# Attention and first message stage of a four-layer graph network: bias products, the last carry, and the destination side moved

## The edit

In attention, `project` issues its two bias products ahead of the wait for the turned `z`, and in the last chunk two additions to x and the edge product of the chunk before move behind the carry. In the first message stage, VectorE takes the whole destination side (center, spread, finish), the bias and the residual sum of the chunk before ahead of the wait for the gathered rows; ScalarE's square and root of the source side move behind `bring("n", 2 * c + 1)`.

```diff
--- before.py
+++ after.py
@@ -743,14 +743,19 @@
                 values(c)
                 if more:
                     dst_scores(c + 1)
-                add_x1("n", 2 * c + 1)
+                if more:
+                    add_x1("n", 2 * c + 1)
                 sums(c)
-                if c:
+                if more and c:
                     add_x1("e", c - 1)
                 nc.vector.tensor_tensor(hd[:, c % 2], hd[:, c % 2], bc_feat(own_weight), ALU.mult)
                 dve.wait_ge(kept, c + 1)
                 nm.chain(dve, c, keep[:])
+                if not more:
+                    add_x1("n", 2 * c + 1)
                 divide(c)
+                if not more:
+                    add_x1("e", c - 1)
             add_x1("e", EC - 1)
 
         @block.scalar
@@ -814,11 +819,12 @@
 
             def project(kind, k):
                 n = job[kind, k]
-                pe.wait_ge(turned_sb, n)
                 if n > 2:
                     pe.wait_ge(x_added, n - 2)
                 for lo, hi in ((0, 512), (512, Q * P)):
                     nc.tensor.matmul(pW[:, n % 2, lo:hi], one[:], brow[:, 0:hi - lo], start=True, stop=False)
+                pe.wait_ge(turned_sb, n)
+                for lo, hi in ((0, 512), (512, Q * P)):
                     for q in range(lo // P, hi // P):
                         last = nc.tensor.matmul(pW[:, n % 2, q * P:(q + 1) * P], tsb[:, n % 2, q * P:(q + 1) * P], g.w0[:],
                                                 start=False, stop=(q == hi // P - 1))
@@ -839,9 +845,9 @@
                 if c:
                     pe.wait_ge(kept, c)
                 nc.tensor.matmul(prow, cum[:, C - 1:C].to_broadcast([P, K1]), g.ident[:], start=True, stop=True).then_inc(cum_rowed, 1)
-                if c:
-                    project("e", c - 1)
                 if more:
+                    if c:
+                        project("e", c - 1)
                     quads("n", 2 * c + 2)
                 pe.wait_ge(kept, c + 1)
                 nm.turn(pe, c, run[:, :, C - 1])
@@ -849,6 +855,8 @@
                 if more:
                     project("n", 2 * c + 2)
                     quads("n", 2 * c + 3)
+                else:
+                    project("e", c - 1)
             quads("e", EC - 1)
             project("e", EC - 1)
 
@@ -1011,19 +1019,19 @@
             dve.drain()
             for c in range(EC):
                 x = g.xd[:, part(c), :]
+                n1 = w.center(dve, x)
+                w.spread(dve, n1)
+                if c:
+                    dve.wait_ge(filled, at(use["turn", "hd", c - 1], 1))
+                w.finish(dve, n1, hd[:]).then_inc(h_ready, 1)
+                bias(x)
+                if c:
+                    add_r("e", c - 1)
                 dve.wait_ge(rows[c % 2], GAT * (c // 2 + 1))
                 n0 = w.center(dve, ring[:, c % 2])
-                n1 = w.center(dve, x)
                 dve.drain().then_inc(ring_free, 1)
                 w.spread(dve, n0)
-                w.spread(dve, n1)
-                bias(x)
-                if c:
-                    add_r("e", c - 1)
                 w.finish(dve, n0, swap(hs))
-                if c:
-                    dve.wait_ge(filled, at(use["turn", "hd", c - 1], 1))
-                w.finish(dve, n1, hd[:]).then_inc(h_ready, 1)
                 dve.wait_ge(masked, c + 1)
                 dve.drain()
                 nc.vector.tensor_tensor_scan(flat(run), flat(mask), flat(hs), 0.0, ALU.mult, ALU.add)
@@ -1086,17 +1094,16 @@
                     bring("n", 0)
                     hidden("n", 0)
                 w.square(act)
-                w.square(act)
+                w.root(act)
                 if c:
                     keep_g("e", c - 1)
-                w.root(act)
-                w.root(act)
-                if c:
                     bring("n", 2 * c)
                     hidden("n", 2 * c)
                 keep_g("n", 2 * c)
                 bring("hd", c)
                 bring("n", 2 * c + 1)
+                w.square(act)
+                w.root(act)
                 more = 2 * c + 2 < NC
                 if more:
                     w.square(act)
```

More of the change, by code:

```diff
@@ L1013, in _ @@
                 x = g.xd[:, part(c), :]
-                dve.wait_ge(rows[c % 2], GAT * (c // 2 + 1))
-                n0 = w.center(dve, ring[:, c % 2])
                 n1 = w.center(dve, x)
-                dve.drain().then_inc(ring_free, 1)
-                w.spread(dve, n0)
                 w.spread(dve, n1)
+                if c:
+                    dve.wait_ge(filled, at(use["turn", "hd", c - 1], 1))
+                w.finish(dve, n1, hd[:]).then_inc(h_ready, 1)
                 bias(x)
@@ L1022, in _ @@
                     add_r("e", c - 1)
+                dve.wait_ge(rows[c % 2], GAT * (c // 2 + 1))
+                n0 = w.center(dve, ring[:, c % 2])
+                dve.drain().then_inc(ring_free, 1)
+                w.spread(dve, n0)
                 w.finish(dve, n0, swap(hs))
-                if c:
-                    dve.wait_ge(filled, at(use["turn", "hd", c - 1], 1))
-                w.finish(dve, n1, hd[:]).then_inc(h_ready, 1)
                 dve.wait_ge(masked, c + 1)
```

## What the kernel has to compute

```python
h = jnp.maximum(_layernorm(x, axis=-1), 0.0)
x = x + _L0_gnn_ref(h, edge_index, W, att_src, att_dst, bias)
    # e = leaky_relu(a_src[src] + a_dst[dst]); softmax of e over each dst, self loop included
    # out = segment_sum(alpha * (h @ W)[src], dst) + bias
h = jnp.maximum(_layernorm(x, axis=-1), 0.0)
x = x + _L1_gnn_ref(h, W1_l, W1_r, b1, W2_l, W2_r, b2, edge_index)
    # mean = segment_sum(h[src], dst) / deg
    # hid = relu(mean @ W1_l.T + h @ W1_r.T + b1)
    # out = mean_over_edges(hid) @ W2_l.T + hid @ W2_r.T + b2
...
```

## Baseline

| what | us |
|---|---|
| median of 3 runs (lowest, highest) | 4549.53 (4546.8, 4558.02) |
| span of the profiled execution | 4542.9 |
| VectorE (DVE) busy | 2979.4 (66%) |
| TensorE (PE) busy | 2332.8 (51%) |
| GpSimd (POOL) busy | 3367.2 (74%) |
| ScalarE (ACT) busy | 955.6 (21%) |
| `z` written in chunks 0 to 13 of attention | 575.0 to 1066.2 (starts) |
| `mean` scaled in chunks 0 to 13 of the first message stage | 1150.1 to 1623.6 (starts) |

### Profiler output for the unedited kernel

How to read it: one execution, slowest core, us unless ns; L and a number is a source line. 1 busy time by engine, 2 the same in 40 slices (tenths; PEclk the granted TensorE clock), 3 DMA queues, 4 the chain that set the end, 5 groups by cost and what they waited for, 6 DMA issues and landing times. The chain is left out here.

```text
span 4542.9 us, 32857 instructions
## 1 busy us (share of the span) xinstructions
PE 2332.8 (51%) x9656; PEld 1497.2 (33%) x9656; DVE 2979.4 (66%) x3965; ACT 955.6 (21%) x1485; POOL 3367.2 (74%) x3151
## 2 busy tenths in 40 slices
PE   6840167764787830000533332078774667667663
PEld 6730144443555520000533322022221434434432
DVE  9986477775888856666311111078774899999995
ACT  0002122221455521111000000055452111111110
POOL 7777777774777747776688888777774777777776
PEclk9975555555899965555555555589897777777776
DMA  1024444441444432222122222255552111111110
GB/s 31 14 66 150 113 94 101 100 100 57 152 160 156 160 109 68 68 68 74 7 5 5 5 5 5 5 187 177 162 162 80 30 26 30 30 29 29 29 31 9
DMA packets 348979, 327.95 MB, mean 72 GB/s; under 512 B 223275, under 2 KB 295862, under 8 KB 347596
## 3 DMA queue, kind: packets, MB, share of 16 engines
q1 hardware_dynamic: 81568, 230.25, 14.2%
q0 software_dynamic: 144256, 45.62, 10.6%
q10 hardware_dynamic: 122976, 49.99, 4.9%
HBM read 170.38 MB, written 156.58 MB: 72 GB/s over the span
## 5 line engine op out<-in xcount | busy, mean ns | idle before, releaser
L548 POOL DMA_INDIRECT ring<-x_table,pos x784 | 777.3, 991 | 338.8 <-issue 243.3
L1416 POOL DMA_INDIRECT sum_table<-e_add_rows,e_add_idx x392 | 612.5, 1563 | 119.5 <-issue 118.3
L1990 PE MATMUL g_pX<-w,g_h_T 128*128 128x512 f32 x784 | 443.8, 717 | 159.4 <-DVEq L1844 159.1
L548 POOL DMA_INDIRECT ring<-con_table,pos x392 | 401.9, 1025 | 153.9 <-issue 121.9
L1808 POOL DMA_INDIRECT out_x<-g_out_rows,end_index x392 | 415.9, 1061 | 121.2 <-issue 118.9
L548 POOL DMA_INDIRECT ring<-h_table,src x392 | 404.8, 1033 | 129.8 <-issue 123.8
L548 POOL DMA_INDIRECT ring<-g_table,pos x392 | 377.1, 962 | 166.6 <-issue 124.2
L347 POOL DMA_INDIRECT x_dst<-in_x,dst x392 | 374.0, 954 | 128.8 <-issue 128.8
L1708 PE MATMUL f_pH<-f_T,w2in 128*128 128x448 f32 x672 | 308.6, 600 | 217.4 <-DVE f_T L1581 217.4
L1468 PE MATMUL e_pS<-e_values,e_equal 128*128 128x18 f32 x784 | 169.1, 378 | 383.3 <-DVEq L1442 383.3
L167 ACT ACTIVATE norm_sq<-norm_xc 128x896 f32<-128x896 f32 x168 | 157.0, 949 | 852.8 <-DVE norm_xc L140 667.3
(11 more groups left out here) (346 smaller groups left out, 5066.9 us busy)
## 6 DMA issues: line engine op xcount, KB each, us to landing
f_sums<-sum_table ACTq DMA_DIRECT2D x126, 238.0 KB
sum_table<-c_zero SPq DMA_DIRECT2D x39, 715.0 KB
g_table<-c_g SPq DMA_DIRECT2D x42, 448.0 KB, 2.6
h_table<-a_xp SPq DMA_DIRECT2D x28, 560.0 KB, 3.5
a_x<-in_x SPq DMA_DIRECT2D x28, 448.0 KB, 6.0
b_h_node<-h_table ACTq DMA_DIRECT2D x28, 448.0 KB, 5.1
b_x_node<-in_x SPq DMA_DIRECT2D x28, 448.0 KB, 5.1
x_table<-b_x_node SPq DMA_DIRECT2D x28, 448.0 KB, 2.5
```

Source lines behind the costliest of these rows:

```text
L548: pool.indirect_dma_start(out=ring[:, t, :], out_offset=None, in_=table, in_offset=bass.IndirectOffsetOnAxis(ap=idx[:, c * C + t:c * C + t ...
L1416: pool.indirect_dma_start(out=g.sums[b], out_offset=bass.IndirectOffsetOnAxis(ap=aidx[:, c % 2, t:t + 1], axis=0), in_=add[:, c % 2, t, :] ...
L1990: last = nc.tensor.matmul(pX[d % 2][:, j * 512:(j + 1) * 512], tsb[:, 0, quad], g.w3[:, (2 * d + j) % 4, :], start=True, stop=True)
```

## Forecast, written ahead of the run

The prediction took a mean-to-mean loop through ScalarE's source square in the first message stage as the bound: 4549.5 + 126 + 9 - 4.5 + 25 - 3 = about 4702 us, range 4650 to 4780.

## Timing with the edit

New time over old: 1.019, so slower.

The changed kernel took 4636.7 us (4632.69 to 4642.37) against 4548.16 us of the kernel before on the same chip: ratio 1.019, 95% interval 1.0178 to 1.0202, or 88.5 us slower.

A forecast was written before the change was run, and what follows sets the result against it.

The forecast's parts named there:

- the loop: First message stage: mean through ScalarE's source square to the next mean, forecast at about 47 us against 36.5 per chunk.
- There is hardly any wait for rows to fill, except in the first chunk.: First message stage: VectorE is nearly full, having waited for gathered rows only 0.42 us.
- Mean to source square takes 26.0 us.: First message stage: time from the mean until ScalarE can start the source square behind the second node chunk's turn, 26.0 us.
- the clock term: First message stage: TensorE idles longer before hidden layers; a lower granted clock adds 2 or 3 us per chunk, 25 us.
- 24.0 - 4.4 + 0.6: First message stage: spread to next mean, 24.0 us, less 4.4 for four operations moved before the rows, plus 0.6 for the root.
- the sum for 12 chunks: First message stage: the longer loop costs 10.5 us more in each of 12 chunks, 126 us.
- The last chunk loses some 9 us by the same loop, the first gains 4.5.: First message stage's end chunks: the last loses some 9 us by the loop, the first gains about 4.5 us.
- Attention gains 3 us at its tail.: Attention, paced by gathers: only its tail gains, by two additions and a bias product, about 3 us.
- the case that the gathers pace the stage: First message stage, opposing case: ScalarE reaches the source square before rows matter; the kernel takes about 4537 us.

## Looking back

### Why the direction was right and the size wrong

**The main cause, as measured.** In the first message stage ScalarE took the square of the source rows behind the turn of the second node chunk. TensorE reaches that turn only after the edge product of the last mean and the whole first node chunk, so each mean waited for work that hung on the mean before it. VectorE then stood idle for 6.86 us ahead of the source spread in a steady chunk, and the step from mean to mean went from 36.5 to 44.4 us. Moving that square and root on ScalarE to just behind the hidden layer of the first node chunk, from the second chunk on, and nothing else, took the kernel from 4636.7 to 4578.3 us. That is 58 of the 93.7 us that the message stage's part of the change costs. With VectorE's centerings put back together and ScalarE's order kept, it stayed at 4641.7 us. The other 35 us were gone when the centerings stood together and the squares and the roots were pairs again on both engines: that took 4537.7 us, and the step was 36.4 us. So the loop is not new as such: before the change it went through the squares behind the hidden layer of the last mean, 12.5 + 24.0 = 36.5 us, and the change made it longer.

**"There is hardly any wait for rows to fill, except in the first chunk."** Right in the main. The 0.42 us was read in one chunk; the kernel before waited 21.0 us for rows in 8 of the later chunks, 14.2 us of it in two of them:

```profile
1164.42 1.10 DVE L138 TENSOR_REDUCE norm_bank<-ring 128x28 f32<-128x896 f32 x1 [9.43 <-DMA ring<-x_table,pos]
```

That is little against the loop. With VectorE's wait for the rows put back ahead of the destination side, the rest as changed, the time was 4638.6 us, and in a steady chunk VectorE's waits for ScalarE were the same 2.99 and 6.86 us. Only the first chunk could use the place.

**"Mean to source square takes 26.0 us."** Too long: it took 1339.32 - 1316.01 = 23.3 us. The position was the right one, but TensorE's part was read off the old trace, where the turn of the mean and the first four products behind it ran slowly (1.75, 2.07 and 1.91 us, at a granted clock of 0.50, the 1.2 GHz level) and now took 0.99, 1.12 and 1.02 us (1.00, the 2.4 GHz level). So this term and the clock term below failed for one reason. The rest of the loop was sized well: square start to spread 1.0 us, spread to next mean 20.1 us where 24.0 - 4.4 + 0.6 = 20.2 was said. So the loop was 44.4 us and not 47. Without this fault the sum for 12 chunks would have been about 90 us and not 126: VectorE's rows give 12 steps of 36.9 us before on average, not 36.5, and 44.4 after. Some 32 of these 36 us are the shorter loop, the others the longer step of before. They are the larger part of the miss.

**"A lower granted clock lengthens the loop, 25 us more."** This step failed, in sign. The mean granted clock between the first and the last mean did fall, from 0.91 to 0.82, but not on the path. TensorE's rows of the changed kernel, the same chunk:

```profile
1337.81 0.95 PE L1132 MATMUL c_pT<-ident,c_h_node 128*128 128x128 f32 x7 [0.81 <-ACT c_T L1067]
1346.24 0.40 PE L197 MATMUL c_pm<-ident,c_running 128*32 128x128 f32 x1 [7.48 <-DVEq L1039]
1346.44 3.19 PE L1143 MATMUL c_pT<-c_T,w1r 128*128 128x512 f32 x4
1352.32 3.35 PE L1143 MATMUL c_pT<-c_T,w1r 128*128 128x512 f32 x4 [2.69 <-ACT c_hid_T L1076]
```

and of the kernel before:

```profile
1301.99 1.75 PE L1125 MATMUL c_pT<-ident,c_mean 128*128 128x128 f32 x7 [3.92 <-DVE c_mean L1047]
1303.79 2.07 PE L1133 MATMUL c_pT<-c_T,w1l 128*128 128x512 f32 x2
1305.65 1.91 PE L1134 MATMUL c_pT<-c_T,w1r 128*128 128x512 f32 x2
```

The long idle stretch moved from ahead of the mean's turn (3.92 us) to ahead of the carry's turn (7.48 us). The slow products behind it are those of the second node chunk, twice four for 3.19 and 3.35 us at a granted clock of 0.50, where before they took 1.77 us each at 1.00, and VectorE has other work meanwhile. The mean's turn now follows only 1.51 us of idle time and runs fast. The Trainium skill, page "TensorE: Matmul & The Clock Gate", section "Part 1: The HAM clock gate", says that the default state is throttled and that activity releases it; the traces agree, with slow rows of nearly double duration behind the 3.92 and 7.48 us gaps. The gap just before doesn't settle it alone: with the source square early, the products behind a gap of 2.38 us took 3.89 us, and with only the wait for the rows put back in front, those behind one of 2.32 us took 2.14 us.

**"The last chunk loses some 9 us by the same loop, the first gains 4.5."** Right in size: in the profiled pair the last step and the stage's tail lost 6.2 + 2.7 = 8.9 us, and the way from attention's end to the first mean gained 4.0 us.

**"Attention gains 3 us at its tail."** Right in place, too small. The attention part alone took 4543.0 us against 4550.6, 7.6 us less. From the last chunk's first score to the start of its last addition it was 26.8 us in place of 38.7. Two additions of 1.1 us were counted, but not the waits in front of them, 1.53 and 4.64 us for TensorE's products. With the carry put ahead of those additions they had 0.19 us and nothing left to wait for; the last `z` came 7.2 us sooner after the chunk's first score. From there to the last addition it took 6.4 us and not 11.2: TensorE made the last bias products and the products by W in 1.77 + 1.83 us, where before they took 2.07 + 2.07 + 1.64 + 1.65 = 7.4 us. That part varies: in two of the trial kernels with the same attention code the last wait was 7.42 and not 4.30 us. The bias products moved alone took 4550.1 us, no measurable gain, though the waits of the tail were 3.8 us shorter in the trace; there the last two groups still took 3.35 + 3.36 us. By these two medians most of the gain comes with the new order of the last chunk, which was not tried by itself, and their intervals overlap (0.9974 to 0.9994 and 0.9981 to 1.0).

**The sum.** 152 us were forecast by adding 126, 9, 25, less 4.5 and 3; 88.5 were measured. The loop was 36 us too high, the clock term 25 us, and attention about 5 us too low: 66 us together, against a miss of 64. The forecast also gave 4537 us for the case that the gathers pace the stage and only its first and last chunk and attention's tail count; that doesn't come out of its own terms: 4549.5 - 4.5 - 3 is 4542, and with the 9 us of the last chunk 4551.

**What is left open.** With the source square early the kernel still took 35.3 us more than the attention part alone (4578.3 - 4543.0). TensorE's slow products don't explain it, as the kernel before had them too (2.07 and 1.91 us). In the chunk that was read, with such products in both, the way from the mean to the spread was 11.9 us, 0.6 less than before, and from there to the next mean 28.5 us, 4.5 more. There VectorE now centers the source rows (2.2 us), which it used to do while ScalarE was still at the hidden layer of the last mean, and waits 0.45, 1.14 and 0.39 us for three single answers of ScalarE. With the early centering and the pairs both back, all of it came back; what each of the two is worth was only read from these rows and not tried by itself.

### What to carry to other kernels

When work moves on one engine, look at where its partner engine's half is put in that engine's fixed order, and follow the order backwards: if it stands behind something that hangs on the last turn's result, there is a loop, and if that is longer than the step, its length is the new step. When you size such a loop, ask which of its rows in the old trace ran at the low clock, and whether they still will. Before filling a wait, see how long it is in the steady state (21.0 us over 13 steps here), not in the first chunk (19.61 us). In a loop where engines hand results to and fro, leave independent work where it covers a wait, and try keeping two independent requests together, so that one answer's latency covers the other's.

### What the runs showed of the hardware

The mean granted clock of a stage doesn't tell what the clock costs. The changed kernel had the lower mean (0.82 against 0.91), and yet the products on its path ran faster, 1.12 and 1.02 us against 2.07 and 1.91 us for the same work; what counts here is which instructions stand behind the long idle stretch. The level can also change from step to step in one execution: with the source square early, seven steps of 40.2 to 40.8 us had slow products behind the mean, and four of 38.7 us did not.

Two bias products per tile, issued ahead of a wait and not behind it, raised the granted clock in attention from 0.53 to 0.61 with about the same number of TensorE instructions (540 and 543 recorded in 260 us), and the time did not change measurably (4550.1 against 4550.6 us). The likely reason, not tried by itself, is that TensorE now does this work inside what used to be idle time, so that its gaps are shorter.
